# Attention's side work on TensorE placed on other steps of its blocks

### Which function is being tuned?

```python
x = x + 0.5 * ffn(layernorm(x))
x = x + attn(layernorm(x))
x = x + 0.5 * ffn(layernorm(x))

def attn(x):                       # B, N, D = 4, 1024, 128; H = 16, Dh = 8
    q = rms_norm(heads(x @ Wq.T), qn_w)
    k = rms_norm(heads(x @ Wk.T), kn_w)
    v = heads(x @ Wv.T)
    p = softmax(einsum('bhnd,bhmd->bhnm', q, k) * Dh ** -0.5)
    return merge(einsum('bhnm,bhmd->bhnd', p, v)) @ Wo.T
```

### Which lines change?

Only the plan of attention's blocks changes: the step on which a fill stands, and the order of VectorE's items that goes with it. No operation is added or taken away. In the first four blocks of a batch (`k < 4`) `turn_x` goes to step 0, `wo2` to step 1, the projections to steps 4 and 6 (3 and 5 for k = 3), and `turn_a4` to step 7. Three quarters of the root (`rsqrt`) move from the end of block k = 3 into block k = 4, whose `turn_a4` and two `turn_qk` go to steps 4, 5 and 7. Blocks 1 to 4 of the first batch are moved in a like manner.

```diff
--- before.py
+++ after.py
@@ -271,30 +271,36 @@
                 items += [("split", t, None), ("turn_qk", t, t - EARLY + 1)]
             items += sum(add, []) + part
         elif K == 1:
-            items = evac + turn_o + [("turn_x", 8, 3), ("qkv", 8, 4)] + add[0] + [("qkv", 9, 5)] + add[1]
+            items = evac + turn_o + [("turn_x", 8, 3), ("qkv", 8, 4)] + add[0] + [("qkv", 9, 6)] + add[1]
             items += [("sums", 8, None)] + add[2] + [("sums", 9, None)] + add[3] + part[:1]
         elif K == 2:
-            items = evac + turn_o + [("turn_x", 10, 3)] + norm(norms[1])[1:] + [("qkv", 10, 5)] + add[0] + [("qkv", 11, 6)]
+            items = [("turn_x", 10, 0)] + evac + turn_o + norm(norms[1])[1:] + [("qkv", 10, 4)] + add[0] + [("qkv", 11, 6)]
             items += add[1] + [("sums", 10, None), ("sums", 11, None)] + rsqrt_of(8, 12)[:2]
         elif K == 3:
-            items = evac + rsqrt_of(8, 12)[2:] + turn_o + [("turn_x", 12, 3), ("split", 8, None), ("qkv", 12, 4)]
+            items = [("turn_x", 12, 0)] + evac + rsqrt_of(8, 12)[2:] + turn_o + [("qkv", 12, 3), ("split", 8, None)]
             items += [("qkv", 13, 5), ("sums", 12, None), ("turn_qk", 8, 7), ("sums", 13, None)] + add[0]
         elif K == 4:
-            turn_a, wo = out(5, 6)
-            items = evac + [("turn_x", 14, 1)] + turn_o + [("qkv", 14, 3), ("qkv", 15, 4), ("split", 9, None)] + turn_a
+            turn_a, wo = out(6, 6)
+            items = [("turn_x", 14, 0)] + evac + turn_o + [("qkv", 14, 3), ("split", 9, None), ("qkv", 15, 5)] + turn_a
             items += wo + [("sums", 14, None), ("turn_qk", 9, 7), ("sums", 15, None)] + add[0] + rsqrt_of(12, 16)[:1]
         elif prep and k < 4:
             t = first + 2 * k
-            turn_a, wo = out(5, 6)
-            items = evac + [("turn_x", t, 1)] + turn_o + [("qkv", t, 3), ("qkv", t + 1, 4)] + p[0] + turn_a + p[1]
-            items += wo + p[2] + [("sums", t, None)] + p[3] + [("sums", t + 1, None)] + sum(add, [])
+            turn_a, wo = out(7, 1)
+            at = 3 if k == 3 else 4
+            items = [("turn_x", t, 0)] + evac + wo + turn_o + p[0] + [("qkv", t, at)] + p[1] + [("sums", t, None)] + p[2]
+            items += [("qkv", t + 1, at + 2)] + p[3] + [("sums", t + 1, None)] + turn_a + sum(add, [])
             if k == 3:
-                items += rsqrt_of(first, first + BT)
+                items += rsqrt_of(first, first + BT)[:1]
         elif prep:
             t = first + 2 * (k - 4)
             turn_a, wo = out(4, 6)
             items = evac + [("split", t, None)] + turn_o + p[0] + [("turn_qk", t, 3), ("split", t + 1, None)] + turn_a
             items += p[1] + [("turn_qk", t + 1, 5)] + p[2] + wo + p[3] + sum(add, [])
+            if k == 4 and K != 4:
+                root = rsqrt_of(first, first + BT)
+                items = evac + root[1:3] + turn_o + root[3:] + [("split", t, None)] + [(kind, n, 4) for kind, n, _ in turn_a]
+                items += p[0] + [("turn_qk", t, 5), ("split", t + 1, None)] + p[1] + p[2] + [("turn_qk", t + 1, 7)] + p[3]
+                items += sum(add, [])
             if K == 5:
                 root = rsqrt_of(12, 16)
                 items = evac + [("split", t, None)] + turn_o + root[1:2] + [("turn_qk", t, 3), ("split", t + 1, None)] + root[2:3]
```

### What did one profiled run look like?

One profiled execution on the slowest core, in us unless ns is written; L12 is line 12 of the kernel. 1 busy time (PEld: TensorE's weight loads), 2 busy tenths in 40 slices (PEclk: granted clock), 3 DMA queues, 4 the chain that ended last, 5 costly groups with the idle time before them and its releaser, 6 DMA issues.

```text
span 895.5 us, 16523 instructions
## 1 busy us (share of the span) xinstructions
PE 789.0 (88%) x5457; PEld 421.2 (47%) x5457; DVE 464.5 (52%) x1749; ACT 750.8 (84%) x1028; POOL 334.7 (37%) x403
## 2 busy tenths in 40 slices
PE   4499899999689998999898989998889789999993
PEld 3378788888212222222222222322122278888883
DVE  7866422578566576235554554343533466522355
ACT  3348788866599999999999999999999758888882
POOL 2767777646401210102000111000670625776443
PEclk9999999999899999999999999999999979999998
DMA  7623433321110000000000000032111112432543
GB/s 235 159 78 94 124 94 86 118 68 41 50 38 11 1 1 1 1 1 1 1 1 1 1 1 2 1 116 74 39 55 29 40 39 66 127 94 78 160 126 101
DMA packets 65097, 52.77 MB, mean 59 GB/s; under 512 B 7846, under 2 KB 58839, under 8 KB 65008
## 3 DMA queue, kind: packets, MB, share of 16 engines
q1 hardware_dynamic: 55920, 34.73, 14.5%
q0 software_dynamic: 9088, 16.94, 5.8%
HBM read 29.56 MB, written 23.90 MB: 60 GB/s over the span
## 4 chain that ended last, share of the span: by engine, by line
PE 49%; ACT 28%; issue 12%; DVE 8%; DMA 1%; SPq 1%; POOL 1%; ACTq 0%; POOLq 0%; DVEq 0%
ACT arena L1423 27%; PE psum L1504 14%; PE psum L1519 12%; PE psum L1619 7%; PE psum L1605 3%; PE psum L1538 3%; PE psum L1581 2%; PE psum L1483 2%; PE psum L1492 2%; PE psum L1576 1%; PE psum L1549 1%; DVE prod L1315 1%; PE psum L1544 1%; POOL chosen_y L821 0%; SPq L745 0%
## 5 line engine op out<-in xcount | busy, mean ns | idle before, releaser
L1423 ACT ACTIVATE arena<-psum 128x1024 f32<-128x1024 f32 x512 | 472.9, 1141 | 12.9 <-PE psum L1605 12.7
L1619 PE MATMUL psum<-arena,V 128*16 128x512 f32 x2048 | 269.9, 599 | 0.6 <-ACT arena L1423 0.5
L813 POOL DMA_INDIRECT sorted_x<-XN,dest x128 | 124.1, 969 | 144.8 <-DVE dest L974 107.6
L1396 ACT ACTIVATE arena<-psum,arena 128x256 f32<-128x256 f32 x312 | 138.2, 474 | 29.7 <-PE psum L1504 29.3
L1504 PE MATMUL psum<-arena 128*128 128x256 f32 x624 | 151.3, 386 | 1.0 <-DVE arena L1063 0.6
L1519 PE MATMUL psum<-arena 128*128 128x256 f32 x624 | 148.6, 381 | 0.0
L1605 PE MATMUL psum<-weights 32*128 32x512 f16 x1024 | 101.4, 386 | 50.7 <-ACT arena L1423 45.0
L821 POOL DMA_INDIRECT chosen_y<-own,y_at x108 | 105.8, 979 | 74.7 <-DVE own L1070 49.5
L1504 PEld LDWEIGHTS psum<-arena 128*128 128x128 f32 x624 | 114.6, 194 | 15.9 <-issue 2.0
L1519 PEld LDWEIGHTS psum<-arena 128*128 128x128 f32 x624 | 113.3, 191 | 13.0
L1605 PEld LDWEIGHTS psum<-weights 32*128 32x128 f16 x1024 | 25.9, 91 | 193.2 <-ACT arena L1423 169.3
(11 more groups left out here) (176 smaller groups left out, 761.2 us busy)
## 6 DMA issues: line engine op xcount, KB each, us to landing
xs<-sorted_x SPq DMA_DIRECT2D x78, 130.0 KB, 2.3
weights<-in_L_ffn_W_dram SPq DMA_DIRECT2D x2, 2048.0 KB, 9.3
weights<-in_L_ffn_W_dram SPq DMA_DIRECT2D x16, 256.0 KB, 6.6
weights<-chosen_y SPq DMA_DIRECT2D x4, 1024.0 KB, 5.6
sorted_x<-zeros SPq DMA_DIRECT2D x23, 130.0 KB, 2.9
X<-in_L_attn_x_dram SPq DMA_DIRECT2D x8, 256.0 KB, 4.3
sorted_x<-XN,dest POOLq DMA_INDIRECT x128, 2.3
weights<-chosen_y SPq DMA_DIRECT2D x1, 2048.0 KB, 8.6
```

Source lines behind the costliest of these rows:

```text
L813: pool.indirect_dma_start(xs_dram, bass.IndirectOffsetOnAxis(ap=dest[:, k, i:i + 1], axis=0), XN[:, i, :], None).then_inc(scattered[G.g], 16)
L1396: act.activation(hid[:, N % 2, c, :], bank[c][:, 0:ST], ACT.Relu, bias=wbuf[:, N % 2, B1_AT + c:B1_AT + c + 1]).then_inc(relu_done, 1)
L1423: act.activation(probs[:, u % PSLOTS, :], psum[:, at:at + 2, :].rearrange("p b n -> p (b n)"), ACT.Exp, scale=UNSCALE).then_inc(exp_done, 1)
L1619: mm = pe.matmul(bank[6][32 * j:32 * j + VW, :], V[:, b % 2, c, 4 * g + j, :], probs[:, u % PSLOTS, j % 2 * 512:(j % 2 + 1) * 512], start= ...
```

### How fast was the old version?

| what | value |
|---|---|
| median of 3 runs | 896.32 us |
| profiled execution | 897.29 us |
| span of its profile | 895.5 us |
| PE busy | 789.0 us (88%) |
| ScalarE (ACT) busy | 750.8 us (84%) |
| VectorE (DVE) busy | 464.5 us (52%) |
| GpSimd (POOL) busy | 334.7 us (37%) |
| exponentials of attention (L1423) | 512, from 230.6 to 709.8 us |

### What was predicted before the run?

The prediction took ScalarE's exponentials to set attention's pace, with TensorE waiting for them in every step without a fill. Its terms, -3.9 + 2.8 + 1.3 = +0.2 us, were called a wash; it gave 896.0 us, range 892.5 to 899.0.

### Did it help?

Change in run time: +0.18%.

The changed kernel takes 897.87 us against 896.49 us (medians of 20 runs each): a ratio of 1.0018, 95% interval 1.0011 to 1.0025. It is slower, by 1.0 to 2.2 us. The execution that was traced took 899.07 us, 1.2 above the median.

A forecast was written before the change was run, and what follows sets the result against it.

The forecast's parts named there:

- mechanism: Attention: two adjacent projections build 0.64 us of TensorE backlog beyond the score buffers; free steps between leave little.
- sign: Whole kernel: 896.0 us forecast; chances: faster 0.22, same 0.64, slower 0.14.
- Perfect spreading: Attention's blocks: about twelve slow ones could each lose 0.40 us, at most 4.8 us; 3.9 us counted.
- The first block of the second half loses 1.4 us, twice: K=12 and K=20: turn_qk waits behind root operations, turn_o, scaling, split and turn_a's copy, some 1.4 us each.
- r_turn and turn_qk on one step and bank cost 1.3 us: K=20, step 7: TensorE also waits for a 0.69 us copy, claimed to cost another 1.3 us.
- the last step, from the sum to the figure and its sign: Whole kernel: -3.9 + 2.8 + 1.3 = +0.2 us, called a wash, then 896.0 us predicted.
- the two other ends: Whole kernel: about 900 us if waits are longer and first-half backlog carries on; near 892.5 if score buffers hide waits.

### Why was the prediction right in its mechanism and wrong in its sign?

**The main cause.** A block of attention here is eight steps with two exponentials of ScalarE each, and the fills are TensorE's side work on those steps. In the first block of a batch's second half (K=12 and K=20) the change puts nine operations of VectorE, three quarters of the root for the norm of q and k, between the copy of the value sums that opens the block and the split of q and k into 16-bit halves. `turn_qk`, the fill that transposes the split rows, then waits 1.74 us on TensorE, and the two blocks take 1.51 and 1.62 us longer. In K=20 `r_turn`, a fill of the next routing, now shares step 7 and PSUM bank 7 with a `turn_qk` and waits until VectorE has copied that one out, another 1.05 us. Together that is +4.2 us, against 3.6 us that the new steps in the first halves give, with a free step between a block's two projections. With the part in K=12 and K=20 alone put into the kernel before, K=12 took 16.20 instead of 14.67 us, K=20 17.34 instead of 14.66, and the kernel 901.26 instead of 897.03 us. With the root of the changed kernel put back to the end of the block before, K=12 fell from 16.18 to 14.44 us.

**"Perfect spreading is worth at most 4.8 us, and I count 3.9": right, a little high.** Measured 3.63 us (0.71 + 1.45 + 1.47). The second and third batch gave about 1.46 of their 1.66 us each; the first batch only half of its 1.44, so that is the part that was oversized. The mechanism held: a projection's step takes 2.15 us, a backlogged step without a fill 1.51, and ScalarE's pace is 1.83; with a free step between, the scores made ahead in PSUM last, and ScalarE ran 48 exponentials without a gap where it had stood still once in each such block.

**"The first block of the second half loses 1.4 us, twice": right, 1.51 and 1.62 us.** The second figure is K=20 with `r_turn` moved out of the way (16.28 us) against K=20 before (14.66). The chain was the one forecast: six root operations behind the value copy, those of `turn_o`, three more, GpSimd's scaling, the split, the copy of `turn_a4`. TensorE's wait was 1.74 us, of which the scores made ahead hid a little. One link was too short: the split took 1.84 us (421.24 to 423.08) instead of 1.3, mainly since its first cast took 0.71 us instead of 0.28, while GpSimd scaled the next tile beside it (421.17 to 421.79). The kernel before already showed it: the split of the same tile took 1.62 us there (417.60 to 419.22), its first cast 0.49 us beside GpSimd's multiply (417.31 to 417.94), and in both traces the cast ended 0.15 or 0.16 us after the multiply; the next tile's, with GpSimd idle, took 0.28. The Trainium skill, SBUF — State Buffer, section "SBUF: two separate sides", says that VectorE and GpSimd share a port pair, which some of VectorE's operations and GpSimd's hold as an exclusive lock; these times agree with that, though no run here took GpSimd's work away.

**"r_turn and turn_qk on one step and bank cost 1.3 us": right, near enough.** With `r_turn` moved to step 6, K=20 took 16.28 instead of 17.33 us at full clock, 1.05 less.

**What failed: the last step, from the sum to the figure and its sign.** The terms summed to +0.2 us, but the time given, 896.0 us, lies 0.3 below the time before, and no row carried that difference. Measured at full clock the terms are -3.63, +3.13 and +1.05: attention becomes 0.55 us longer (460.27 against 459.72), close to the sum and on the other side of zero from the figure. By the medians the kernel loses 1.4 us (1.0 to 2.2), which is inside the range. Of the two other ends that were named, neither came: the waits were 0.3 us longer than forecast, but no backlog of the first halves was needed for the loss (K=12 took 16.20 us with the old first halves too), and the scores made ahead hid only some 0.2 of the 1.74 us.

**What the sum left out.** It had no term for TensorE's clock. In one of three traces of the changed kernel TensorE ran for 3.8 us at 1.2 instead of 2.4 GHz behind the wait in K=20, and that block took 18.73 instead of 17.33 us, 1.4 us more. Among the 20 timed executions that traced one and four others have a mean granted clock of 0.982 or 0.983, the other fifteen 0.985; the five are the five slowest, by 1.4 us in the mean, and without them the median would be 897.38 instead of 897.87 us. So some 0.5 of the 0.8 us between 0.55 and the measured 1.4 goes with the lower clock, if it fell at the same place in the four that were not traced, which is not shown; the last 0.3 us stays open.

**Also not foreseen: leaving the root where it was is not free either.** With the root left at the end of the block before (K=11 and K=19) and the projections on their new steps, it ends after the next value copy is due: K=11 took 15.84 instead of 14.81 us and K=19 15.33 instead of 14.80, and the value matmuls waited 1.06 us for the copy. The move takes these 1.6 us away and pays about 3.5 us in K=12 and K=20 for it (1.75 each, against the run with the root put back). The shortest attention of all the runs, 457.43 us with the part in the first halves alone, still holds that 1.6 us; the kernel then took 0.9970 of the time before (0.9958 to 0.9983).

### What carries over to other kernels?

When a slot on one engine is moved, follow the other engine's list that goes with it: here the spacing on TensorE was worth 3.6 us, and nine small VectorE operations that had been free in the idle end of a block cost some 3 us in two blocks where they stood between a copy and a split. Two fills that share a buffer are better kept a step apart: on one step the second one paid 1.05 us here for the first one's copy. And when the terms of a sum nearly cancel, give the sum itself: a wash with a sign of its own needs a row.

### What did the runs show of the hardware that was not expected?

- Ten waits of 1.74 to 1.75 us on TensorE, in the same two blocks (K=12 and K=20) of five traces, were followed by a fall of the granted clock to half once, for 3.8 us from 544.0 us on, 1.2 us after the wait had ended; nine times it stayed at 1.00. The Trainium skill, TensorE: Matmul & The Clock Gate, Part 1, says that a hardware monitor sets the clock by how busy the engine has been recently. The one fall, behind a wait, agrees; the nine others show that the wait alone does not decide it.
- Between 712 and 735 us, where attention passes to the second feed-forward stage, the mean granted clock was 0.78 in the trace of the kernel before, 0.93 in the changed kernel with `r_turn` on a step of its own and 1.00 with the root put back, and from the last value copy to the end they took 183.2, 181.5 and 180.0 us. It does not look like one execution's chance: with the root put back four of five timed executions had a mean granted clock of 0.989 or 0.990 over the whole kernel, and 17 of the kernel before had 0.984 to 0.986. Why it goes with an edit at least eleven blocks earlier is not shown. Since the time there moved by more than attention did (3.2 against 1.4 us), a difference of a few tenths of a per cent is better read from the stretches that the edit touches than from the total.
